# Moving 28 weight sums from the first FFN product into the attention, with a third sum buffer

**Trace summary.** One profiled execution on the slowest core, in us unless ns is written; L12 is line 12 of the kernel. 1 busy time (PEld: TensorE's weight loads), 2 busy tenths in 40 slices (PEclk: granted clock), 3 DMA queues, 4 the chain that ended last, 5 costly groups with the idle time before them and its releaser, 6 DMA issues.

```text
span 2235.0 us, 35941 instructions; the slowest of 8 cores (2214.5 to 2235.0 us)
## 1 busy us (share of the span) xinstructions
PE 1904.4 (85%) x11992; PEld 1055.1 (47%) x11992; DVE 1283.6 (57%) x2224; ACT 1078.4 (48%) x1629; POOL 366.5 (16%) x544
## 2 busy tenths in 40 slices
PE   0220999999999999997898988899889979999996
PEld 0220556675757666674443434344445434444443
DVE  3981755555565555656666566767756244545461
ACT  4985335665656556664646565666488200000000
POOL 0100000000000000000022121222122322324240
PEclk9655999999999999999999999999999989999998
DMA  9999355665556555665278787897899876666661
GB/s 307 330 323 338 116 177 202 223 217 217 212 198 244 196 208 207 225 233 179 81 250 291 262 312 262 307 332 278 259 310 304 253 270 205 212 197 217 192 209 38
DMA packets 89588, 524.70 MB, mean 235 GB/s; under 512 B 12480, under 2 KB 12736, under 8 KB 38592
## 3 DMA queue, kind: packets, MB, share of 16 engines
q1 hardware_dynamic: 38016, 261.28, 34.3%
q0 software_dynamic: 46784, 244.35, 31.2%
q10 hardware_dynamic: 4608, 16.78, 2.7%
HBM read 472.02 MB, written 50.33 MB: 234 GB/s over the span
## 4 chain that ended last, share of the span: by engine, by line
PE 62%; DMA 15%; DVE 9%; issue 6%; ACT 6%; SPq 1%; DVEq 0%; POOL 0%; ACTq 0%; POOLq 0%
PE bk L1459 18%; PE ac L1280 9%; PE ac L1266 8%; PE bk L1354 8%; DMA ws<-wa 6%; PE ac L1273 4%; DMA ql<-o_d 4%; PE bk L1435 3%; PE op L1332 3%; PE tp L1319 3%; DMA ws<-w 2%; PE sp L1306 2%; DMA ql<-h_d 2%; PE ac L1354 2%; SPq L405 1%
## 5 line engine op out<-in xcount | busy, mean ns | idle before, releaser
L1459 PE MATMUL bk<-w2q,hqT 128*128 128x512 bf16 x2048 | 453.6, 383 | 21.7 <-DVE w2q L595 16.0
L1354 PE MATMUL bk<-wr,xf 128*128 128x512 bf16 x1792 | 408.2, 391 | 39.9 <-DVE wr L595 39.9
L1459 PEld LDWEIGHTS bk<-w2q,hqT 128*128 128x128 bf16 x2048 | 201.6, 99 | 273.3 <-issue 40.2
L1354 PEld LDWEIGHTS bk<-wr,xf 128*128 128x128 bf16 x1792 | 178.1, 100 | 265.7 <-issue 69.8
L1114 ACT ACTIVATE pr<-sp,nb,qs 128x2048 bf16<-128x2048 f32 (+7 forms) x128 | 167.8, 1311 | 255.7 <-DVE nb L843 255.5
L592 DVE TENSOR_SCALAR w2n<-ws,wsc 128x1024 int16<-128x1024 f32 x128 | 125.4, 980 | 216.4 <-PE bk L1459 162.5
L1266 PE MATMUL ac<-xqT,wq 128*128 128x512 bf16 x1024 | 234.6, 385 | 4.2 <-DVE wq L595 4.2
L1280 PE MATMUL ac<-wq,xqT 128*128 128x256 bf16 x2048 | 233.4, 274 | 3.9 <-ACT qT L1063 3.3
L1001 ACT ACTIVATE ss<-ss 128x2048 f32<-128x2048 f32 x116 | 221.3, 1908 | 26.4 <-DMA ss<-wa 12.5
L840 DVE TENSOR_REDUCE mx<-sp 128x1 f32<-128x2048 f32 (+7 forms) x128 | 173.6, 1356 | 69.8 <-PE sp L1307 69.1
L1280 PEld LDWEIGHTS ac<-wq,xqT 128*128 128x128 bf16 x2048 | 199.2, 98 | 28.5 <-issue 4.9
(11 more groups left out here) (158 smaller groups left out, 2387.7 us busy)
## 6 DMA issues: line engine op xcount, KB each, us to landing
ws<-w SPq DMA_DIRECT2D x128, 1024.0 KB, 7.2
ss<-w POOLq DMA_DIRECT2D x82, 1024.0 KB, 6.4
ws<-wa SPq DMA_DIRECT2D x75, 1024.0 KB, 8.0
sz<-w POOLq DMA_DIRECT2D x46, 1024.0 KB, 10.3
ss<-wa SPq DMA_DIRECT2D x18, 1024.0 KB, 13.6
ss<-wp POOLq DMA_DIRECT2D x16, 1024.0 KB, 7.0
h_d<-hr POOLq DMA_DIRECT2D x128, 128.0 KB, 7.4
ws<-wp SPq DMA_DIRECT2D x16, 1024.0 KB, 8.5
```

The lines of the kernel that those rows point to most:

```text
L1354: m = te.matmul(acc[:, :], xf[t][:, cc * P:(cc + 1) * P], wr[f % 2][:, cc * 512:(cc + 1) * 512], start=(cc == 0), stop=(cc == CC - 1))
L1459: m = te.matmul(bk[t][:, :], hqT[q][t][:, (fc % 16) * P:(fc % 16 + 1) * P], w2q[n % 4][:, e * 512:(e + 1) * 512], start=(fc == 0), stop=(f ...
```

**Starting point.**

| | before |
|---|---|
| median of 3 runs | 2237.49 us (2231.98 to 2358.66) |
| the profiled execution | 2236.51 us, span of its slowest core 2235.0 us |
| PE busy | 1904.4 us (85%) |
| DVE busy | 1283.6 us (57%) |
| ACT busy | 1078.4 us (48%) |
| HBM read, written | 472.02 MB, 50.33 MB |
| chain that ended last | PE 62%, DMA 15%, DVE 9%, issue 6%, ACT 6% |

**Computes.**

```python
def _bitlinear(x, w):          # attention: w_qkv, w_proj; the FFN (w1, w2) is alike, plus bias
    s = 127.0 / max(|x|, axis=-1);   xq = clip(round(x * s), -128, 127) / s
    sw = 1.0 / mean(|w|);            wq = clip(round(w * sw), -1, 1) / sw
    return xq @ wq.T

xn = layernorm(x)                                    # x: (4, 2048, 2048)
attn = _bitlinear(softmax(causal(q @ k.T * SCALE)) @ v, w_proj)   # q, k, v = _bitlinear(xn, w_qkv)
h = gelu(_bitlinear(layernorm(xn), w1) + b1)         # w1: (8192, 2048)
ffn = _bitlinear(layernorm(h), w2) + b2              # w2: (2048, 8192)
out = x + attn + ffn
```

**Patch.**

`NS1` goes from 98 to 126, so 125 sums in place of 97 run in the 112 slots (the one before them is number 0), and `late_sum` has 18 sums, one at every fifth unit, in place of 46 at every second. The three buffers `ws` and two `ss` take up 40 KB as before, but up to piece 51 the rounding uses only two of `ws`, and the third is lent to the sums as `ss2`. Piece 53 is the first to be loaded into it again, and waits for the last of the 126 sums. The stores of the attention output are placed at other loads (`store_o`).

```diff
-NS1 = 98
+NS1 = 126
 LATE = N1 + NPJ + N2 - NS1
+SW = NA + 4
+def stage(n):
+    return n % 3 if n < 3 or n >= SW else n % 2
+def stage_before(n):
+    return max(m for m in range(n) if stage(m) == stage(n))
+def stage_full(n):
+    return 16 * len([m for m in range(3, n + 1) if stage(m) == stage(n)])
 def late_sum(u):
-    return [m for m in range(LATE) if 22 + 2 * m == u]
+    return [m for m in range(LATE) if 22 + 5 * m == u]
...
-    ss = [at(f"ss{i}", 2048, F32, 176 + 8 * i) for i in range(2)]
+    ss = [at(f"ss{i}", 2048, F32, (176, 184, 168)[i]) for i in range(3)]
...
             def load_piece(n):
-                s.wait_ge(v_tern.sem, v_tern.at(("read", n - 3, 1)))
-                s.dma_start(out=ws[n % 3][:, :], in_=piece_src(n)).then_inc(ld_w.sem(n), 16)
+                s.wait_ge(v_tern.sem, v_tern.at(("read", stage_before(n), 1)))
+                if stage_before(n) == 2:
+                    s.wait_ge(a_sum.sem, a_sum.at(NA + NS1 - 1))
+                s.dma_start(out=ws[stage(n)][:, :], in_=piece_src(n)).then_inc(ld_w.sem(stage(n)), 16)
...
+                elif n == 2:
+                    g.wait_ge(v_tern.sem, v_tern.at(("read", 2, 1)))
                 else:
-                    g.wait_ge(a_sum.sem, a_sum.at(NA + n - 2))
-                g.dma_start(out=ss[n % 2][:, :], in_=piece_src(NA + n)).then_inc(ld_sum2.sem(n), 16)
-                if n >= 26 and n % 14 == 12:
-                    store_o((n - 26) // 14)
+                    g.wait_ge(a_sum.sem, a_sum.at(NA + n - 3))
+                g.dma_start(out=ss[n % 3][:, :], in_=piece_src(NA + n)).then_inc(ld_sum2.sem(n), 16)
+                if n >= 25 and n % 18 == 7:
+                    store_o((n - 25) // 18)
```

More of the change, by code:

```diff
@@ L295, in build_once @@
     ld_w = ring("ld_w", 3)
-    ld_sum2 = ring("ld_sum2", 2)
+    ld_sum2 = ring("ld_sum2", 3)
     ld_sum3 = ring("ld_sum3", 2)
@@ L589, in tern_half @@
                 if h == 0 and n >= 3:
-                    v.wait_ge(ld_w.sem(n), ld_w.full(n - 3))
+                    v.wait_ge(ld_w.sem(stage(n)), stage_full(n))
                 near = piece_dst(n, lo, hi, True)
-                v.tensor_scalar(near, ws[n % 3][:, lo:hi], wsc[:, 4 + col:5 + col], 1.0, ALU.mult,
+                v.tensor_scalar(near, ws[stage(n)][:, lo:hi], wsc[:, 4 + col:5 + col], 1.0, ALU.mult,
                                 ALU.min).then_inc(v_tern.sem, v_tern.up(("read", n, h)))
@@ L1015, in sum_b @@
             def sum_b(n):
-                piece_sum(NA + n, ss[n % 2], ld_sum2.sem(n), ld_sum2.full(n))
+                piece_sum(NA + n, ss[n % 3], ld_sum2.sem(n), ld_sum2.full(n))
             def x_center(k):
```

**Outcome.** Run time went down by 1.7%.

The changed kernel takes 2199.8 us (median; 2196.6 the fastest) where the kernel before took 2235.8 us beside it: a ratio of 0.983, 95% interval 0.982 to 0.985, so some 36 us or 1.7% less. The forecast was 2214 us, with a range of 2196 to 2231 us. These two medians are over all four executions of each kernel; in one of the four the cores of a die ran at a lower clock and some per cent longer, and the ratios, as well as all times given for the experiments, leave such executions out.

The account below looks back on a forecast made before the run. It took ScalarE and the queue of loads, not TensorE, to set the pace in the first FFN product; 28 + 3 - 8 = 23 us less gave 2214 us, range 2196 to 2231.

Parts of the forecast that it names:

- The loop and its direction: First FFN product: ScalarE and the load queue set the pace, 36 to 38 us a turn, TensorE idling about 4.4.
- The gain: First FFN product, where the 28 sums leave: 28 us of TensorE idle time plus 3 us of clock won.
- Idle time: First FFN product: TensorE gets back 26 to 30 of 39.9 us, as the load still comes late behind its gelu.
- Traffic: First FFN product: less traffic may land the attention output a microsecond or two sooner; ScalarE loses 5.0 us of work a turn.
- Clock: First FFN product: a slightly better TensorE clock than 0.94 gives 2 to 4 us.
- The cost: Attention, where the 28 sums go: 8 us lost, 6 us for the sums and 2 us for the third staging buffer.
- the 28 sums among the slots: Attention: 59 us more ScalarE work, thirteen slots of about 6.5 us holding two sums; charged 6 us.
- the borrowed staging buffer: Last attention group: the third staging buffer's first load waits for the last sum; charged 2 us.
- the strongest way it named to the other side: Attention: double sums delay evacuations and exponentials, output loads stay slow; 15 us won, 40 lost, about 2262 us; slower by over 2%: 0.02.

**Why the prediction was right, and which terms were off.**

**The main cause.** The kernel became faster because 28 loads of 1 MB and their sums left the first FFN product, where they delayed one small load: a row block of the attention output (512 KB), for which VectorE stood 89.7 us in eight waits and, through it, TensorE 39.9 us, with a lower clock behind its waits (0.95 over the product, 1.00 after; all on core 5). With the 28 sums and loads put back the product took 453.7 us, as before (451.3), against 399.9 in the changed kernel. With only the 28 loads put back it took 442.3 us, with only the sums 419.4 us. With all 46 sums and loads kept, and only the row asked for four units earlier, it took 412.5 us.

**The loop and its direction: right.** The prediction said that a loop sets the pace there: gelu, store, load of the row, VectorE's maximum, ScalarE's work with sums in it, next load. Its turn was 36 to 38 us; it is 28.5 us now on core 5, which is 27.63 us of products and 0.89 us of transpositions: there the loop is off TensorE's path. On the other cores a turn takes up to 29.7 us, and some of TensorE's time, 2.7 to 7.8 us in all, still goes to it.

**The gain was undersized: 28 + 3 = 31 us were forecast, 51.4 were measured.** Both terms were too small, the clock by far the most: 28 us of idle time against 34.7 measured, and 3 us of clock against 16.5 (means of the eight cores).

- *Idle time.* It said that TensorE would get back 26 to 30 of 39.9 us, since the row would still come late. TensorE waits 0.7 us on the same core and at most 8 us on any. The row does still come late, by 29.4 us in all where it was 89.7, but of eight waits of 3.7 us on average almost nothing reaches TensorE. On the core where VectorE stands longest, 41.9 us, TensorE waits 7.8.
- *Traffic.* It said that less traffic would bring the row "a microsecond or two" sooner and took 5.0 us of ScalarE's work out of a turn. It was the other way round. The row lands in 6.0 us in place of 11.2. Only the 28 loads put back cost 42.4 us, only ScalarE's 28 sums cost 19.5 us. Part of the loads' effect is place, which the forecast did not look at: with the 28 loads put back and left unread, sending the row just ahead of the 1 MB load in its queue, and not behind it, returned 16.8 us; and in the changed kernel the two rows that still have such a load just ahead take 9.7 us to land, the other six 6.2.
- *Clock.* It gave 2 to 4 us for it. The same 1792 products took 408.2 us before and 388.5 after on core 5, at a granted clock of 0.95 and of 1.00: 19.7 us, half of the idle time again (13.5 to 19.7 us over the cores). Some products of the kernel before took 634 ns where 379 is usual; after, on core 5, none took over 379, and on five other cores some still did. Before, the engine had 15 waits for weights of up to 4.1 us. In one turn, behind waits of 3.6 and 3.2 us, the granted clock fell from 1.00 to 0.50, the lower level (1.2 GHz), and was back at 1.00, 2.4 GHz, within some 12 us; in the kernel after it is 1.00 over the whole product on this core. The Trainium skill, "TensorE: Matmul & The Clock Gate", Part 1, says that the gate has two states, 1.2 GHz for an idle engine and 2.4 GHz for a busy one; the trace agrees, with 0.50 behind the waits and 1.00 in the busy stretches around them.

**The cost was undersized too, 8 us against 12.1.** For the 28 sums among the slots 6 us were forecast and 4.4 measured: right in kind, ScalarE had slack, and its wait for the maxima shrank by 32 us (on core 5). The forecast put a slot at about 6.5 us; with the units between them it is 798.9 / 112 = 7.1 us, and nothing else in it rests on that. For the borrowed staging buffer 2 us were forecast, and the last group grew by 7.7 us. The last sum ended at 1011.5 us, so piece 53, and in the same queue piece 54 and the eight row blocks for the FFN, went out together; the next load of a piece then took 22.6 us where it took 15.3 before. VectorE waited 9.5 us for it (2.2 before; 4.0 to 9.6 over the cores, where it was 0 to 3.2):

```profile
1002.44 10.28 SPq L407 DMA_DIRECT2D ws<-w  x3
1012.94 6.02 SPq L417 DMA_DIRECT2D xf<-xf_d  x8
1020.21 0.33 SPq L407 DMA_DIRECT2D ws<-w  x1
```

With the same 126 sums but all three staging buffers the last group took 94.7 us. So the buffer, and not the sums, costs it.

**What the forecast did not price at all** is what the third sum buffer is worth. With 126 sums on two buffers slots 0 to 111 took 838.2 us against 803.3, for ScalarE then stood 76 us for its pieces, and the kernel was at a ratio of 0.995 to the kernel before. The forecast took the buffer's help for granted; the strongest way it named to the other side, sums that delay the exponentials, is part of what happens without it: TensorE's waits for them grew from 18.9 to 33.2 us on core 5.

**The sum.** The profiled stretches add up to -51.4 + 12.1 - 0.6 for the others, or -39.9 us; 36 us were measured between the medians. Forecast was -23. The gain and the cost were both undersized and have opposite signs, so the range just held the result. That is in part luck: at the cost that was forecast, 8 us and not 12.1, the kernel would have come out at some 2196 us, the lower end of the range.

**What to carry to other kernels.**

When bulk loads share a stretch with a small load that an in-order engine waits for, price the bulk by what it adds to the small load's landing before pricing the compute that it feeds: here the loads were worth two to three times the arithmetic. Look also at what stands just ahead of the small load in its queue. Ask first whether the small load can simply go out earlier: asking for it four units earlier gave a ratio of 0.979 (0.971 to 0.987) with all the work still in place, as good as the whole change (0.983). And when TensorE's idle time is cut into waits of a few microseconds, add what its clock gives back: here 16.5 us beside 34.7 of idle time.

**What was not expected of the hardware.**

- A load of 512 KB took 6.0 us to land at a DMA share of 0.73 and 11.2 at 0.82, with 1 MB loads in flight beside it; issued four units earlier, at a share of 0.95, it took 14.3 us (medians of core 5). The landing time rises much faster than the DMA share. But the share is not all of it: in the two slower cases a 1 MB load of the same queue went out just ahead of each of the eight rows, in the first ahead of two of them.
- Order within a queue counts, but as a part: with the same bytes, going ahead of a 1 MB load and not 1.1 to 3.7 us behind it brought the row from 11.9 to 9.0 us. The Trainium skill, "DMA: Bandwidth & Descriptors", Queues, rings and completion order, says that a DMA engine takes turns between the queues. That the descriptors of one ring are taken in their order it says of the queues of SyncE and ScalarE, and this load is in GpSimd's. The run fits both: the order moves the row, and other traffic still holds it up.
